# A three-layer graph attention kernel: the first step laid out by hand, and the first weight splits shared with GpSimd

### What is the reference?

```python
# x (64, 128, 256) float32, adj (64, 128, 128) int32; L = 3 layers, D = 256, hidden width 1024
h = relu(layernorm(x))
mask = adj + eye > 0
for l in range(3):
    si, sj = h @ attn_w[l, :256], h @ attn_w[l, 256:]
    s = si[:, :, None] + sj[:, None, :] + attn_b[l]
    s = where(s >= 0, s, 0.2 * s)
    a = softmax(where(mask, s, -inf))
    y = layernorm(h + einsum('bij,bjd->bid', a, h), g1[l], beta1[l])
    ff = gelu(y @ W1[l] + b1[l]) @ W2[l] + b2[l]          # 256 -> 1024 -> 256
    h = layernorm(y + ff, g2[l], beta2[l])
return x + h
```

### What does the change do?

The order of the first step (`l == 0`, `i == 0`) is written out per engine instead of going through the common body. GpSimd forms all of `W1lo` and chunks 0 to 3 of `W2lo` in the prologue; it also adds the bias rows and forms `hres[0]` in the first step. VectorE brings the statistics of group 3 forward in the prologue, and forms those of group 4 in the first step. The row copy of `sj` (`sj_rows`) goes to a bank of `F` and, for group 3, replaces a store and a load through DRAM. The transpose of `e` of group 2 and its aggregation move on TensorE from chunks 6 and 7 of the first step into chunks 0 and 1 of the second. In every later step the transpose of `e` and its copy on ScalarE stand at chunk 5 instead of chunk 6. The transfer of `adj` of group 2 is issued ahead of the row transfers.

```diff
@@ -295,10 +295,10 @@
                 sp.dma_start(dst[:, :, :], src.rearrange("l (k p) -> p l k", p=P),
                              allow_slow_non_contiguous=True).then_inc(s_const2, 16)
             load_x(3)
+            load_adj(2)
             load_rows(0, s_rows)
             load_aw(1, s_rows)
             load_rows(1, s_rows)
-            load_adj(2)
             load_adj(3)
             with sp.Fori(HEAD, ITEMS) as n:
                 load_x(n)
@@ -373,6 +373,15 @@
 
             rstd(0, mv0, in_mv, ve0, rs0, in_rs)
             rstd(1, mv0, in_mv, ve0, rs0, in_rs)
+            pool.wait_ge(w1_hi, KH)
+            for c in range(0, KH, 2):
+                cols = slice(c * P, (c + 2) * P)
+                nc.gpsimd.tensor_tensor(W1lo[:, :, cols], W1raw[:, :, cols], W1hi[:, :, cols].bitcast(F32),
+                                        ALU.subtract).then_inc(w1_ready, 2)
+            pool.wait_ge(w2_hi, KH)
+            for c in range(0, 4, 2):
+                nc.gpsimd.tensor_tensor(W2lo[:, c:c + 2, :], W2raw[:, c:c + 2, :], W2hi[:, c:c + 2, :].bitcast(F32),
+                                        ALU.subtract).then_inc(w2_ready, 2)
             rstd1(0)
             rstd(2, mv0, in_mv, ve0, rs0, in_rs)
             rstd(3, mv0, in_mv, ve0, rs0, in_rs)
@@ -383,7 +392,27 @@
                 pool.wait_ge(s_res, 16 * (g + 1))
                 nc.gpsimd.tensor_tensor(xs[:, g, :, :], xs[:, g, :, :], xin[:, :, :], ALU.add).then_inc(o_ready, 1)
 
+            def first_body():
+
+                split_g(0, 0)
+                pool.wait_ge(s_rows, 16 * ROWS)
+                for l in range(2):
+                    nc.gpsimd.tensor_tensor(row(l, CB), row(l, CB), row(l, B2), ALU.add).then_inc(cb_ready, 1)
+                rstd1(1)
+                pool.wait_ge(n1_done, GPI)
+                pool.wait_ge(cb_ready, 2)
+                pool.wait_ge(t_ready, GPI * 3)
+                nc.gpsimd.tensor_tensor(hres[0][:, :, :], xin[:, :, :], row4(0, G1), ALU.mult).then_inc(hres_steps, 1)
+                pool.wait_ge(hres_steps, 1)
+                nc.gpsimd.tensor_tensor(hres[0][:, :, :], hres[0][:, :, :], row4(0, CB), ALU.add).then_inc(hres_steps, 1)
+                split_h(1, 1)
+                rstd(4, mv0, in_mv, ve0, rs0, in_rs)
+                split_g(0, KH - 1)
+
             def body(l, i, p):
+                if l == 0 and isinstance(i, int) and i == 0:
+                    first_body()
+                    return
                 nxt, prev = at(l, i, 1), at(l, i, -1)
                 split_g(at(l, i, 0), 0)
                 if nxt is not None:
...
@@ -522,12 +551,24 @@
                 for c in range(KH):
                     gelu(n, l, c)
                     start = l == 0 and isinstance(i, int) and i == 0
-                    if c == 1 and start:
-                        features(3)
+                    if start:
+                        if c == 2:
+                            features(3)
+                        if c == 4:
+                            normalise1(nxt)
+                        if c == 5:
+                            affine_h(nxt, 0, 1)
+                        if c == 6:
+                            exps(far)
+                            copy_eT(far)
+                        if c == KH - 1:
+                            features(4)
+                            exps(last)
+                        continue
                     if c == 1:
                         if last_of_layer(l, i):
                             w1_hi_part(l + 1, 0, 2)
-                        if first_of_layer(l, i) and not start:
+                        if first_of_layer(l, i):
                             w2_hi_part(l, 4, 5)
                     if c == 2 and nxt is not None:
                         normalise1(nxt)
@@ -537,22 +578,20 @@
                         if nxt is not None:
                             affine_h(nxt, layer(l, i, 1), 1 - p)
                     if c == 4:
-                        if start:
-                            exps(far)
                         if last is not None:
                             load_sj(last)
                         if input_group(l, i, 4) is not None:
                             features(input_group(l, i, 4))
                     if c == 5:
+                        if far is not None:
+                            copy_eT(far)
                         if last is not None:
                             add_si(last, 1 - p)
                         if last_of_layer(l, i):
                             w1_hi_part(l + 1, 2, 5)
-                        if first_of_layer(l, i) and not start:
+                        if first_of_layer(l, i):
                             w2_hi_part(l, 5, KH)
                     if c == 6:
-                        if far is not None:
-                            copy_eT(far)
                         if last_of_layer(l, i):
                             w1_hi_part(l + 1, 5, 7)
                             w2_hi_part(l + 1, 0, 4)
@@ -807,38 +846,62 @@
             statistics1(0, xin)
             dve.wait_ge(bn1, GPI)
             aggregate1(0)
-            w1_lo(0, 0, 2)
             statistics0(2)
-            w1_lo(0, 2, 4)
             dve.wait_ge(in_bn, GPI * 3)
             aggregate0(2)
-            w1_lo(0, 4, KH)
-            mask(2)
-            big_mask(2)
             minus_mean(2)
-            dve.wait_ge(s_const2, 16 * CONSTS2)
-            first_h()
             statistics0(3)
             dve.wait_ge(in_bn, GPI * 4)
             dve.wait_ge(in_nmr, 3)
             aggregate0(3)
-            reciprocal(1)
-            residual(1, 1)
-            dve.wait_ge(mv1_done, GPI)
-            statistics1(1)
-            dve.wait_ge(bn1, GPI * 2)
-            dve.wait_ge(rs1_steps, 2)
-            aggregate1(1)
-            w2_lo(0, 0, 2)
+            mask(2)
+            big_mask(2)
+            dve.wait_ge(s_const2, 16 * CONSTS2)
+            first_h()
             dots(2, 2, 0)
             copy_s(2, 2, 0, 0)
+            reciprocal(1)
             minus_mean(3)
-            mask(3)
+
+            def first_body(rows_s):
+
+                split_g(0, 1)
+                residual(1, 1)
+                dve.wait_ge(mv1_done, GPI)
+                statistics1(1)
+                dve.wait_ge(bn1, GPI * 2)
+                dve.wait_ge(rs1_steps, 2)
+                aggregate1(1)
+                split_g(0, 2)
+                scores(2, rows_s)
+                split_g(0, 3)
+                dots(3, 3, 0)
+                split_g(0, 4)
+                dve.wait_ge(w2_ready, 4)
+                w2_lo(0, 4, KH)
+                statistics0(4)
+                dve.wait_ge(in_bn, GPI * 5)
+                dve.wait_ge(in_nmr, 4)
+                aggregate0(4)
+                split_g(0, 5)
+                mask(3)
+                big_mask(3)
+                copy_s(3, 3, 1, 0)
+                split_g(0, 6)
+                reciprocal(2)
+                scores(3, rows_s)
+                minus_mean(4)
+                mask(4)
+                dve.wait_ge(cb_ready, 2)
+                dve.wait_ge(hres_steps, 2)
+                h_rows(1, 1, 0)
 
             def body(l, i, p):
                 n, nxt, far, last, prev = at(l, i, 0), at(l, i, 1), at(l, i, 2), at(l, i, 3), at(l, i, -1)
                 new = input_group(l, i, 4)
-                start = l == 0 and isinstance(i, int) and i == 0
+                if l == 0 and isinstance(i, int) and i == 0:
+                    first_body(F[:, 1, :, :])
+                    return
                 for c in range(KH):
                     if c == 3 and prev is not None:
...
@@ -1055,22 +1107,30 @@
             def body(l, i, p):
                 n, nxt, far, prev = at(l, i, 0), at(l, i, 1), at(l, i, 2), at(l, i, -1)
                 first = isinstance(i, int) and i == 0
+                start = first and l == 0
+                second = l == 0 and isinstance(i, int) and i == 1
                 for c in range(KH):
                     w1(n, p, l, c, first)
-                    if c == LAG and l == 0 and isinstance(i, int) and i == 0:
-                        pe.wait_ge(r_done, GPI * 2)
-                        sj_rows(far, T)
-                    if c == 6 and far is not None:
+                    if start and c == KH - 1:
+                        pe.wait_ge(t_ready, GPI * 3)
+                        sj_rows(3, F[:, 1, :, :])
+                    if second and c == 1:
+                        aggregate(nxt, nxt)
+                    if second and c == LAG:
+                        pe.wait_ge(t_ready, GPI * 4)
+                    if c == 5 and far is not None and not start:
                         transpose_e(far)
-                    if c == KH - 1 and far is not None:
+                    if c == KH - 1 and far is not None and not start:
                         aggregate(far, group(l, i, 2))
                     if c >= LAG:
                         w2(n, p, l, c - LAG, first)
```

(31 more changed lines are left out.)

### What does the profiler show before the change?

How to read it: one execution, slowest core, us unless ns; L and a number is a source line. 1 busy time by engine, 2 the same in 40 slices (tenths; PEclk the granted TensorE clock), 3 DMA queues, 4 the chain that set the end, 5 groups by cost and what they waited for, 6 DMA issues and landing times.

```text
span 1274.7 us, 26889 instructions
## 1 busy us (share of the span) xinstructions
PE 1235.1 (97%) x7940; PEld 1117.0 (88%) x7940; DVE 1153.1 (90%) x2988; ACT 1061.1 (83%) x1938; POOL 573.3 (45%) x536
## 2 busy tenths in 40 slices
PE   4789999999999999999999999999999999999997
PEld 4678898889889989999999999998999999999996
DVE  7889999999999899989998999899989988998755
ACT  5689899898988898888888888888888888888852
POOL 2334445444544444445344434443554555454642
PEclk9889999999999999999999999999999999999999
DMA  8112111111200004000000000000111121121112
GB/s 208 57 42 59 34 34 41 58 33 33 92 9 9 10 18 121 9 8 17 8 8 8 17 8 9 16 11 10 42 50 41 48 67 49 41 62 53 42 34 83
DMA packets 58187, 51.05 MB, mean 40 GB/s; under 512 B 13456, under 2 KB 51216, under 8 KB 58128
## 3 DMA queue, kind: packets, MB, share of 16 engines
q1 hardware_dynamic: 44880, 38.17, 10.1%
q10 hardware_dynamic: 13248, 12.16, 3.3%
HBM read 41.83 MB, written 8.48 MB: 39 GB/s over the span
## 4 chain that ended last, share of the span: by engine, by line
PE 73%; DVE 10%; issue 9%; POOL 3%; ACT 2%; DVEq 1%; DMA 1%; ACTq 0%; POOLq 0%; SPq 0%
PE F L1031 32%; PE U L1006 32%; PE T L981 5%; PE T L990 3%; DVE junk L588 1%; PE T L974 1%; DVE Glo L704 1%; DVE st L600 1%; DVE xs L751 1%; POOL Hlo L366 1%; POOL rs L348 1%; DVE xs L743 1%; DVE st L693 1%; POOL Glo L371 1%; DVE r L686 1%
## 5 line engine op out<-in xcount | busy, mean ns | idle before, releaser
L1031 PE MATMUL F<-W2hi,Ghi 128*128 128x256 f32 x1536 | 443.9, 289 | 6.1 <-DVE Glo L704 5.3
L1031 PE MATMUL F<-W2lo,Ghi 128*128 128x256 f32 x1536 | 429.7, 280 | 0.0
L1031 PE MATMUL F<-W2hi,Glo 128*128 128x256 f32 x1536 | 429.3, 279 | 0.0
L495 ACT ACTIVATE G<-U,b1c 128x512 f32<-128x512 f32 x384 | 264.5, 689 | 156.1 <-PE U L1006 152.1
L371 POOL TENSOR_TENSOR Glo<-G,Ghi 128x512 fp32r<-128x512 f32 x96 | 135.4, 1411 | 419.8 <-ACT Ghi L497 419.8
L1031 PEld LDWEIGHTS F<-W2hi,Ghi 128*128 128x128 f32 x1536 | 290.7, 189 | 22.5 <-issue 9.1
L1031 PEld LDWEIGHTS F<-W2lo,Ghi 128*128 128x128 f32 x1536 | 290.8, 189 | 12.9
L1031 PEld LDWEIGHTS F<-W2hi,Glo 128*128 128x128 f32 x1536 | 290.4, 189 | 0.0
L704 DVE TENSOR_TENSOR Glo<-G,Ghi 128x512 fp32r<-128x512 f32 x288 | 199.3, 693 | 85.7 <-ACT Ghi L497 85.4
L497 ACT ACTIVATE Ghi<-U,b1c 128x512 fp32r<-128x512 f32 x384 | 263.5, 686 | 0.0
L1006 PE MATMUL U<-Hhi,W1hi 128*128 128x512 f32 x768 | 244.2, 399 | 2.0 <-ACT Hhi L516 2.0
(11 more groups left out here) (86 smaller groups left out, 1810.4 us busy)
## 6 DMA issues: line engine op xcount, KB each, us to landing
t<-sj_dram ACTq DMA_DIRECT2D x45, 256.0 KB, 3.1
xs<-in_x_dram SPq DMA_DIRECT2D x16, 512.0 KB, 4.3
xin<-in_x_dram SPq DMA_DIRECT2D x16, 512.0 KB, 3.8
out_dram<-xs SPq DMA_DIRECT2D x15, 512.0 KB, 4.6
adjin<-in_adj_dram SPq DMA_DIRECT2D x16, 256.0 KB, 2.8
W1raw<-in_L_gnn_W_dram SPq DMA_DIRECT2D x3, 1024.0 KB, 8.8
W2raw<-in_L_gnn_W_dram SPq DMA_DIRECT2D x3, 1024.0 KB, 11.3
rows<-in_L_gnn_attn_w_dram SPq DMA_DIRECT2D x3, 256.0 KB, 6.1
```

The lines of the kernel that those rows point to most:

```text
L495: nc.scalar.activation(G[:, c % 2, :], U[:, c % 2, :], ACT.Gelu, bias=b1c[:, l, c:c + 1]).then_inc(gelu_done, 1)
L1031: last = nc.tensor.matmul(F[:, p, b, d0:d0 + D], g[:, toks], w[:, c, :], start=(c == 0 and q % PER == 0 and at_ == 0), stop=(c == KH - 1 a ...
```

### How fast was the old version?

| | before |
|---|---|
| time, median of 3 runs (lowest to highest) | 1276.54 us (1276.42 to 1278.33) |
| profiled execution: its own time | 1276.71 us |
| profiled execution: span | 1274.7 us |
| mean granted TensorE clock | 0.992 |
| busy: PE, PEld | 1235.1 us (97%), 1117.0 us (88%) |
| busy: DVE, ACT, POOL | 1153.1 us (90%), 1061.1 us (83%), 573.3 us (45%) |

### What did the forecast say?

TensorE was taken to set the time after about 85 us, so reaching the second step's work 7 us earlier, less 1 to 3 us for slow clock, left about 5 us: 1271.3 us, range 1267.3 to 1275.3.

### What happened to the run time?

The kernel needs nearly the same time, 0.39% more.

| | before | after |
|---|---|---|
| time, median of 10 runs each (lowest to highest) | 1276.95 us (1276.42 to 1278.33) | 1282.12 us (1278.46 to 1283.55) |
| ratio, 95% interval | 1 | 1.0039 (1.0031 to 1.0048) |
| span of the profiled execution | 1274.7 us | 1281.4 us |
| busy: PE, DVE | 1235.1 us, 1153.1 us | 1234.4 us, 1158.5 us |
| busy: ACT, POOL | 1061.1 us, 573.3 us | 1058.3 us, 586.8 us |

The kernel became 0.39% slower, 5.0 us; the profiled executions lie 6.7 us apart. Nearly all of it arises in the first three steps: the last transpose of `r` on TensorE that both traces show before 120 us starts at 113.7 us before and 119.6 us after, 5.9 us apart, and the last one of the whole program 6.7 us apart. The slow clock does not explain the loss in these two executions: from 36 to 86 us the granted clock was 0.90 after against 0.86 before.

A forecast was written before the change was run, and what follows sets the result against it.

The forecast's parts named there:

- loses the weight splits, the bias rows and half of `hres`: First step and prologue: VectorE drops this work, helping most of TensorE's 5.1 and 5.0 us waits to go.
- with the old durations: Engine-by-engine layout of the new order, each instruction keeping its earlier length; it put the second step's third `w1` 7 us earlier.
- Step one begins about 1 us later: Start of the first step: VectorE's extra work ahead of `first_h` and its wait for GpSimd's `rs0` cost about 1 us.
- The gains of the first step: First step: of 12.1 us of TensorE waits, the first 5.1 and most of the second 5.0 should go.
- The wait for the dot products: First step: TensorE's 5.1 us wait for group 2's dot products before the copy of `sj` should go.
- The wait for `Glo`: First step: most of TensorE's 5.0 us wait should go, as VectorE's `Glo` come between shorter pieces.
- The two ScalarE waits: After group 2's late `eT` copy and a second round of exponentials: two new TensorE waits, about 3 us each.
- The forecast's own other side: Late group 2 aggregation, ScalarE waits and half clock eat the gain, tighter ScalarE order costs each step: 1279 us; slower 0.09.
- The third `w1` of the second step: Second step on TensorE: this starts at about 75 us instead of 81.96, 7 us earlier.
- that allowance: Slow-clock stretches behind the new TensorE waits may take back 1 to 3 us of the 7 us.
- Later steps: Every step after the first: `transpose_e` at chunk 5 should cost nothing, as ScalarE finishes the `hT` part before it.

### Why was the prediction wrong?

**The outcome and its cause.** 1271.3 us (1267.3 to 1275.3) was forecast, and 1282.12 us came. Two things explain it. The first: the work given to GpSimd holds VectorE. Starting from the kernel after with group 2's `e` transposed and its aggregation done earlier (1278.00 us), the work was put back on VectorE in two parts: the low parts of the weights gave 1276.62 us, and the bias rows and `hres[0]` as well gave 1272.44 us, together 0.45% or 5.7 us by the ratios to the kernel before (1.0013 and 0.9968). The second: group 2's `e` is transposed only in the second step, behind which ScalarE, TensorE and VectorE queue up. Transposing and aggregating it earlier alone took the kernel from 1282.12 to 1278.00 us, 0.26% or 3.3 us by the ratios; done on the kernel with the low parts back on VectorE, it was worth 0.35% or 4.5 us. Within the uncertainty neither cause is the larger.

**The step that failed: VectorE "loses the weight splits, the bias rows and half of `hres`".** It was booked as a pure saving, in a layout "with the old durations". In the trace after, VectorE pays for them in another coin: a dot product of 0.42 us takes 1.48 us beside GpSimd's subtraction of `W1`, `Glo` takes 1.92 instead of 0.68 us and one dot product 2.60 us beside `hres[0]`. In the prologue that is 5.1 us of hold against the 2.5 us (0.66 + 0.67 + 1.19) that VectorE spent on `W1lo` before, and in the first step 1.1 us beside the bias rows and 3.4 us beside `hres[0]`, against the 4.3 us (1.85 + 1.22 + 1.22) of doing both itself. A further 2.2 us fell beside `Hlo`, which GpSimd formed before as well, but which VectorE's dot products now met. Where the low parts alone were given to GpSimd in the kernel before, it cost 1.9 us (ratio 1.0015). VectorE did not lose all of the splits either: it kept chunks 4 to 7 of `W2lo`, now in one piece behind the held instructions.

The hold could have been seen in the trace before, where one small instruction of VectorE met two of GpSimd:

```profile
58.53 1.26 DVE L610 SCALAR_TENSOR_TENSOR nmr<-mv,rs 128x4 f32<-128x4 f32 x1 [1.18 <-POOL rs L348]
```

```profile
58.46 3.08 POOL L366 TENSOR_TENSOR Hlo<-hT,Hhi 128x512 fp32r<-128x512 f32 x2
```

The same instruction takes 0.16 us where GpSimd is idle. `Glo`, right behind it in the same stretch, took its usual 0.68 us, so not every instruction beside GpSimd is held.

**"Step one begins about 1 us later".** It began 4.35 us later, at 41.25 instead of 36.90 us. With the low parts back on VectorE it began at 37.91 us, 1.0 us later. That this is the forecast number is partly luck: VectorE formed `W1lo` itself in that kernel, which the forecast had taken off it. By itself this delay was not the loss: that kernel still took 1281.12 us.

**The gains of the first step.** The wait for the dot products went as forecast (5.1 us). The wait for `Glo` shrank from 5.0 to 1.3 us, but another took its place, 4.9 us for the low part of chunks 4 to 7 of `W2`, which stands in VectorE's stream behind the held `Glo` and dot products. With group 2 handled earlier and all of GpSimd's added work back on VectorE this wait was gone; one of 1.8 us for chunks 0 to 3 stood earlier in the step.

**The two ScalarE waits.** They came as described, behind the copy of `eT` and behind the second round of exponentials: 3.3 and 1.6 us, where about 3 us each were forecast. What the forecast left out is what the late aggregation does to VectorE, which stood idle for 5.7 us until 83.0 us. With the aggregation done earlier this wait is gone. The forecast's own other side (a late aggregation and ScalarE's waits eat the gain, 1279 us) named this cause, but not the hold.

**The third `w1` of the second step.** "About 75 us instead of 81.96" was laid out with the old durations; it came at 86.74 us. In the kernel with group 2 handled earlier and without GpSimd's added work it came at 75.04 us, and the time was 1272.44 us. That is no proof of the layout as it was forecast, since both the order and the sharing of work differ in that kernel; the agreement with 75 is in part luck. It shows that a start of the second step this early is within reach once the durations are the old ones. Of some 7 us gained at that point, 4.2 were left between the profiled spans (1274.7 and 1270.5 us); TensorE ran at half clock from 74.9 to 78.4 us there. The forecast had allowed 1 to 3 us for that, and that allowance was about right.

**Later steps.** That the move to chunk 5 costs nothing was right: alone it gave a ratio of 0.9995 (0.9986 to 1.0005).

**What stays open.** The hold and the early order were not separated in every combination. Giving back the low parts on top of the kernel after moved it by 0.04%, on top of the earlier order by 0.13%, and the intervals of either pair overlap. The bias rows and `hres[0]` were given back only on top of both other edits, never alone. That kernel also moved this work to the end of VectorE's first step, so the 0.32% may contain the better place as well as the hold that is gone; the rows speak for the hold, since 5.5 of the 6.0 us by which `W2lo` came earlier are restored lengths. Whether GpSimd could keep the work at a place where VectorE runs nothing that is held was not tried. Nor was the clock separated from the waits: it was 0.994 or 0.995 in all six executions of the kernel of 1272.44 us, and 0.991 to 0.994 in those of the kernel before. The last 0.8 us between the two profiled executions, which arise after 120 us, were not followed up.

### What carries over to other kernels?

GpSimd beside a VectorE that is already full is not free capacity: before work is moved there, look at which VectorE instructions will run beside it, and price a short one at up to the length of the GpSimd instruction next to it (here 1.48 us beside 1.44, and 1.92 and 2.60 us beside 2.4 and 2.7). An instruction of the old trace that already runs beside GpSimd shows the price. A durations-only layout of a new order is worth making, but each duration must be checked for what will run beside it in its new place. And when a transpose on one engine is moved behind a step boundary, look for the engine whose fixed stream has the reader ahead of something that the first engine soon needs.

### What did the runs show of the hardware that I had not expected?

Beside a stream of GpSimd instructions, VectorE's short ones took turns with them: three dot products of 0.42 us ended 1.41 us apart, in step with GpSimd's subtractions of 1.44 us, so the small instructions suffer most (3.5 times as long). A tiny `tensor_scalar` of 128x4, with one tensor as input, took 1.10 instead of 0.23 us. GpSimd lost little in the same stretch: its four subtractions took 5.76 us, 1.44 us each, and its `Glo` of the same size takes 1.28 to 1.32 us in the kernel after with less going on beside it. The run without GpSimd's first-step additions was also the steadiest, 1272.24 to 1272.97 us in six runs, against 1278.46 to 1283.55 us in ten of the kernel after; why was not looked into.
